# Gated layers: rotary table and scales loaded in the phase before, sine products, root and first expansion moved ahead

**Trace summary.** The page is one execution under the profiler, slowest core; times in us unless marked ns, Lnnn a source line. Parts: engine busy times, 40 slices in busy tenths (PEclk is TensorE's granted clock), DMA queues, the critical chain, the costliest instruction groups (busy, mean ns, idle before and its releaser), DMA issues. The chain is left out here.

```text
span 2432.0 us, 30695 instructions
## 1 busy us (share of the span) xinstructions
PE 2141.4 (88%) x10652; PEld 1160.0 (48%) x10652; DVE 1377.3 (57%) x2694; ACT 1033.5 (42%) x1756; POOL 1354.5 (56%) x743
## 2 busy tenths in 40 slices
PE   6999999999696978999999997668989989889896
PEld 3444444444373744444444443335555555555554
DVE  5566666675387635666666752265464544545443
ACT  2344444444383313444444441244445444454441
POOL 1378889889201013788898894165343464434421
PEclk8999999999797989999999998869999999999998
DMA  2000000000400000000000003221011111110101
GB/s 88 1 5 9 5 9 10 10 9 9 140 1 1 27 0 1 5 10 5 9 10 10 10 10 145 64 67 35 23 48 26 53 44 53 53 27 26 35 1 69
DMA packets 55841, 70.60 MB, mean 29 GB/s; under 512 B 19859, under 2 KB 30744, under 8 KB 55448
## 3 DMA queue, kind: packets, MB, share of 16 engines
q1 hardware_dynamic: 52444, 67.20, 9.0%
q10 hardware_dynamic: 3260, 1.64, 0.2%
HBM read 39.32 MB, written 12.58 MB: 21 GB/s over the span
## 5 line engine op out<-in xcount | busy, mean ns | idle before, releaser
L505 POOL TENSOR_TENSOR att_psum_p<-att_probs,att_psum_p 128x1024 f32<-128x1024 f32 (+1 forms) x342 | 811.0, 2371 | 106.8 <-ACT att_probs L548 65.9
L601 DVE TENSOR_REDUCE att_mx<-att_ring 128x1 f32<-128x400 f32 (+1 forms) x1024 | 527.4, 567 | 345.7 <-PE att_ring L672 344.8
L548 ACT ACTIVATE att_probs<-att_st 128x1024 f32<-128x1024 f32 (+1 forms) x416 | 417.1, 1023 | 385.3 <-PE att_st L695 294.6
L713 PE MATMUL att_av<-att_probs,att_v 128*64 128x512 f32 (+1 forms) x1664 | 404.0, 610 | 0.0
L672 PE MATMUL att_ring<-att_k_hi,att_q_hi 64*128 64x400 f32 (+1 forms) x1024 | 271.0, 422 | 51.9 <-DVE att_q_lo L588 28.6
L1808 POOL TENSOR_TENSOR l_raw<-l_raw,l_rden 128x512 f32<-128x512 f32 x128 | 133.1, 1041 | 241.0 <-DVE l_rden L1767 240.9
L672 PEld LDWEIGHTS att_ring<-att_k_hi,att_q_hi 64*128 64x128 f32 x1024 | 140.0, 187 | 248.5 <-DVE att_mx L601 122.7
L695 PE MATMUL att_st<-att_q_hi,att_kd_hi 64*128 64x512 f32 (+1 forms) x832 | 197.3, 428 | 2.2 <-ACT att_v L540 1.4
L713 PEld LDWEIGHTS att_av<-att_probs,att_v 128*64 128x64 f32 (+1 forms) x1664 | 103.6, 138 | 180.5 <-issue 152.5
L1662 ACT ACTIVATE l_raw<-l_raw,l_low 128x256 f32<-128x256 f32 x256 | 127.9, 500 | 130.4 <-DVE l_low L1759 129.4
L695 PE MATMUL att_st<-att_q_lo,att_kd_hi 64*128 64x512 f32 (+1 forms) x832 | 182.1, 397 | 0.0
(11 more groups left out here) (228 smaller groups left out, 3563.9 us busy)
## 6 DMA issues: line engine op xcount, KB each, us to landing
l_t_sin<-l_raw SPq DMA_DIRECT2D x256, 64.0 KB, 2.0
o_scratch<-att_o_sb SPq DMA_DIRECT2D x32, 256.0 KB, 2.4
l_table<-in_c_rotary_dram SPq DMA_DIRECT2D x8, 1024.0 KB, 5.5
fold_o<-o_scratch SPq DMA_DIRECT2D x4, 1024.0 KB, 6.7
out_o<-o_scratch SPq DMA_DIRECT2D x4, 1024.0 KB, 9.5
all_wqkv<-in_L_ffn_wqkv_dram SPq DMA_DIRECT2D x2, 1536.0 KB, 9.7
l_w<-in_L_ffn_w_dram SPq DMA_DIRECT2D x2, 1364.0 KB, 6.4
load_xin<-in_x_dram SPq DMA_DIRECT2D x4, 512.0 KB, 7.1
```

Of the source, the lines that this page charges most:

```text
L505: pool.tensor_tensor(psum_p[0:rows, g % 2, :, :], probs[0:rows, n % PBUFS, :, :], a[0:rows], ALU.add).then_inc(summed, 1)
L548: act.activation(probs[0:rows, n % PBUFS, :, :], st[0:rows, n % 2, :, :], ACT.Exp, scale=DH ** -0.5).then_inc(exped, 1)
L601: dve.reduce_max(mx[:, g % 2, 4 * h + u, t:t + 1], ring[:, (r + h) % RINGS, 0:MCOLS[t][1]], AX.X).then_inc(ring_read, 1)
L713: last = pe.matmul(av[halves[h], :], v[0:rows, kt, cols], probs[0:rows, n % PBUFS, h, :], start=kt == 0, stop=kt == KT - 1)
```

**Timings so far.**

- time, median of 3 runs: 2431.42 us (2429.78 to 2437.29)
- profiled execution, its own time: 2434.13 us
- its span: 2432.0 us
- TensorE busy: 2141.4 us (88%)
- VectorE busy: 1377.3 us (57%)
- ScalarE busy: 1033.5 us (42%)
- GpSimd busy: 1354.5 us (56%)

**Task.**

```python
DIM, DEPTH, HEADS, DIM_HEAD, WINDOW = 256, 2, 8, 64, 128
INNER, HID = 512, 682

def _layer(x, wqkv, qs, ksc, wo, lg, lb, w1, b1, w2, b2):
    b, n, _ = x.shape
    h = shift_token(x)                      # second half of the channels comes from the token before
    q, k, v = jnp.split(h @ wqkv, 3, axis=-1)
    q, k, v = (to_heads(q), to_heads(k), to_heads(v))
    q = l2norm(q) * qs                      # t / max(|t|, 1e-12) per head
    k = l2norm(k) * ksc
    q, k = rotary_xpos(q, k)                # q*cos*scale + rotate_half(q)*sin*scale; k with 1/scale
    o = local_attention(q, k, v)            # windows of 128, each looks at itself and the one before
    x = x + o.transpose(0, 2, 1, 3).reshape(b, n, INNER) @ wo
    h = shift_token(x)
    mu = h.mean(-1, keepdims=True)
    var = h.var(-1, keepdims=True)
    h = (h - mu) / jnp.sqrt(var + 1e-05) * lg + lb
    a, g = jnp.split(h @ w1 + b1, 2, axis=-1)
    return x + (a * jax.nn.gelu(g, approximate=False)) @ w2 + b2
```

**Modification.** Five things change. The first chunk's table and all 12 scale vectors are loaded in the output phase, into tiles that live through both phases, and that phase waits for them at its end instead of right after the issue. In the gated phase the other small loads and the first layer's weights are issued after the turning transfers of the first pass; ScalarE scales the first table at the start of the pass, and the waits for small loads move to the first pass's end. GpSimd splits the first rows before it clears the carried keys and values. On VectorE four sine products instead of two stand ahead of the layer norm's reciprocal, the fifth stands between the two steps of the affine part, and the sixth comes right behind the affine part; ScalarE takes the variance's root after unit 3 instead of unit 4. In `MIDDLE` the first expansion stands ahead of the first spread.

```diff
@@ output_phase, sync
             sp.wait_ge(spilled, 16 * NCH)
+            sp.wait_ge(constants.loaded, 16 * LOADED)
@@
-NLOADS = 38
+NLOADS = 7 * LAYERS
+LOADED = 5 + LAYERS * 2 * 2 * 3
-SINES_AT = [(4, 5), (6,), (7,)] + [()] * (UNITS - 3)
+SINES_AT = [(6,), (7,)] + [()] * (UNITS - 2)
-MIDDLE = [("V", 0), ("V", 1), ("V", 2), ("V", 3), ("B", 0), ("E", 0), ("B", 1), ("E", 1), ("B", 2), ...
+MIDDLE = [("V", 0), ("V", 1), ("V", 2), ("V", 3), ("E", 0), ("B", 0), ("B", 1), ("E", 1), ("B", 2), ...
@@ layers_phase, sync
-            for dst, src, kw in loads:
-                sp.dma_start(dst, src, **kw).then_inc(small_in, 16)
-            load_wo(0)
-            load_w1(0)
-            load_w2(0)
             for c in range(LAYERS * NCH):
                 if c:
                     sp.wait_ge(qk_done, UNITS * c)
-                sp.dma_start(table[:, :, :], cst["tables"][:, :, c % NCH * CH:(c % NCH + 1) * CH]).then_inc(table_in, 16)
+                if c:
+                    sp.dma_start(table[:, :, :], cst["tables"][:, :, c % NCH * CH:(c % NCH + 1) * CH]).then_inc(table_in, 16)
...
                         sp.dma_start(t_sin[r:r + HALF, j % TURNS, :], raw[src:src + HALF, j, :]).then_inc(turned_in[j % TURNS], 16)
+                if c == 0:
+                    load_wo(0)
+                    load_w1(0)
+                    for l in range(LAYERS):
+                        load_small(l)
+                    load_w2(0)
@@ scalar
-                    if b is not None:
-                        scale_table(f, lf)
+                    scale_table(f, lf)
...
-                        if b is not None and j == 4:
+                        if b is not None and j == 3:
                             root_variance(b)
...
-                    if b is None:
-                        act.wait_ge(small_in, 16 * NLOADS)
-                        scale_table(f, lf)
...
+                    if first:
+                        act.wait_ge(small_in, 16 * NLOADS)
                     act.activation(kr[:, :, 0:WIN], kr[:, :, CH:KW], ACT.Copy).then_inc(kv_moved, 1)
@@ vector
-                    for j in range(TURNS // 2):
+                    for j in range(TURNS):
                         sine(f, lf, j)
...
                         dve.scalar_tensor_tensor(hn[:, k, :], hn[:, k, :], ln_g[:, lb, k:k + 1], std[:, :], ALU.mult, ALU.mult).then_inc(scaled, 1)
+                    if f is not None:
+                        sine(f, lf, TURNS)
...
-                    for j in range(TURNS // 2, TURNS):
-                        sine(f, lf, j)
+                    if b is None:
+                        sine(f, lf, TURNS)
+                    sine(f, lf, TURNS + 1)
                     dve.wait_ge(norm_done, f + 1)
@@ gpsimd
+            split_rows(0, 0)
             zero_carried()
-            split_rows(0, 0)
@@ Constants.load
-        sp.wait_ge(self.loaded, 64)
+        sp.dma_start(self.cst["table"][:, :, :], self.cst["tables"][:, :, 0:CH]).then_inc(self.loaded, 16)
+        scales = self.cst["scales"]
+        for l in range(LAYERS):
+            for i, n in enumerate(("L1_ffn_q_scale", "L1_ffn_k_scale")):
+                sv = self.a[n][l].rearrange("(p a) -> p a", a=1)
+                for r in (0, DH):
+                    sp.dma_start(scales[r:r + DH, l, i, 0:1], sv).then_inc(self.loaded, 16)
+                    sp.dma_start(scales[r:r + DH // 2, l, i, 1:2], sv[DH // 2:DH]).then_inc(self.loaded, 16)
+                    sp.dma_start(scales[r + DH // 2:r + DH, l, i, 1:2], sv[0:DH // 2]).then_inc(self.loaded, 16)
```

More of the change, by code:

```diff
@@ L1246 @@
 KW = CH + WIN
+LOADED = 5 + LAYERS * 2 * 2 * 3
 PARTS = [(k, term) for k in range(DT) for term in ((0, 0), (1, 0), (0, 1))]
 TURNS = 4
-SINES_AT = [(4, 5), (6,), (7,)] + [()] * (UNITS - 3)
-MIDDLE = [("V", 0), ("V", 1), ("V", 2), ("V", 3), ("B", 0), ("E", 0), ("B", 1), ("E", 1), ("B", 2), ("E", 2), ("B", 3), ("B", 4), ("E", 3), ("B", 5), ("E", 4), ("B", 6), ("E", 5), ("B", 7)]
+SINES_AT = [(6,), (7,)] + [()] * (UNITS - 2)
+MIDDLE = [("V", 0), ("V", 1), ("V", 2), ("V", 3), ("E", 0), ("B", 0), ("B", 1), ("E", 1), ("B", 2), ("E", 2), ("B", 3), ("B", 4), ("E", 3), ("B", 5), ("E", 4), ("B", 6), ("E", 5), ("B", 7)]
 RING_USES = [("P", j) for j in range(UNITS)] + [step for step in MIDDLE if step[0] != "E"] + [("O", m) for m in range(DT)]
@@ L1278, in layers_phase @@
         ln_b = s.sb("ln_b", [P, LAYERS, DT])
-        scales = s.sb("scales", [P, LAYERS, 2, 2])
-        table = s.sb("table", [P, 4, CH])
+        scales, table = cst["scales"], cst["table"]
         raw = s.sb("raw", [P, UNITS, CH])
@@ L1386, in load_w2, with load_small @@
                 sp.dma_start(w2[0:LASTH, HT1 - 1, :], a["L1_ffn_w2"][l, (HT1 - 1) * P:HID1, :]).then_inc(w2_in, 16)
[L1388 to L1396, removed]
+            def load_small(l):
                 for i in range(2):
                     bv = a["L1_ffn_b1"][l, i * HID1:(i + 1) * HID1]
-                    loads += [(b1[:, l, i, 0:HT1 - 1], bv[0:(HT1 - 1) * P].rearrange("(k p) -> p k", p=P), slow),
-                              (b1[0:LASTH, l, i, HT1 - 1:HT1], bv[(HT1 - 1) * P:HID1].rearrange("(p a) -> p a", a=1), {})]
+                    sp.dma_start(b1[:, l, i, 0:HT1 - 1], bv[0:(HT1 - 1) * P].rearrange("(k p) -> p k", p=P), **slow).then_inc(small_in, 16)
+                    sp.dma_start(b1[0:LASTH, l, i, HT1 - 1:HT1], bv[(HT1 - 1) * P:HID1].rearrange("(p a) -> p a", a=1)).then_inc(small_in, 16)
                 for t, n in ((b2, "b2"), (ln_g, "ln_g"), (ln_b, "ln_b")):
-                    loads.append((t[:, l, :], a["L1_ffn_" + n][l].rearrange("(k p) -> p k", p=P), slow))
-            assert len(loads) == NLOADS
-            for dst, src, kw in loads:
-                sp.dma_start(dst, src, **kw).then_inc(small_in, 16)
-            load_wo(0)
-            load_w1(0)
-            load_w2(0)
+                    sp.dma_start(t[:, l, :], a["L1_ffn_" + n][l].rearrange("(k p) -> p k", p=P), **slow).then_inc(small_in, 16)
             for c in range(LAYERS * NCH):
@@ L1606, in scale_table @@
             def scale_table(c, l):
-                act.wait_ge(table_in, 16 * (c + 1))
+                if not (isinstance(c, int) and c == 0):
+                    act.wait_ge(table_in, 16 * c)
                 for i in range(2):
@@ L1694, in body @@
                 if f is not None:
-                    dve.wait_ge(table_in, 16 * (f + 1))
-                    for j in range(TURNS // 2):
+                    if not (isinstance(f, int) and f == 0):
+                        dve.wait_ge(table_in, 16 * f)
+                    for j in range(TURNS):
                         sine(f, lf, j)
@@ L1775, in body @@
                             finish(FINISH_AT.index(u))
+                    if first:
+                        dve.wait_ge(small_in, 16 * NLOADS)
                     for m in range(DT):
@@ L1784, in _ @@
             dve.sem_inc(y_done, DT)
-            dve.wait_ge(small_in, 16 * NLOADS)
             iterations(dve, body)
@@ L1920, in gated_layers @@
            "sel_t": s.sb("sel_t", [P, UNITS, P], F32R), "mask": s.sb("mask", [P, 2 * WIN]),
-           "mask_first": s.sb("mask_first", [P, 2 * WIN]),
+           "mask_first": s.sb("mask_first", [P, 2 * WIN]), "scales": s.sb("scales", [P, LAYERS, 2, 2]),
+           "table": s.sb("table", [P, 4, CH]),
            "ident": ident, "tables": a["c_rotary"]}
```

**Outcome.** The kernel now needs 1.6% less time.

| | before | after |
|---|---|---|
| time, median of 4 runs | 2432.43 us (2429.78 to 2437.29) | 2394.43 us (2393.46 to 2396.95) |
| profiled execution, its own time | 2434.13 us | 2393.95 us |
| its span | 2432.0 us | 2391.8 us |

The ratio is 0.9843, with a 95% interval of 0.9825 to 0.9861: 38 us faster, where 65 were forecast and the range ended at 2384 us.

A forecast was written before the change was run, and what follows sets the result against it. It took TensorE as the limit in the gated layers' seven full passes and latency in the first pass; 24.5 + 1 (first pass) + 37 + 2 (full passes) = 65 us saved, so 2367 us, range 2358 to 2384 us.

The forecast's parts named there:

- 25.5 us from the first pass: First pass: GpSimd's rotation starts 24.5 us sooner, and moving the two memsets behind the row split saves 1 us.
- 39 us from the seven full passes: Full passes: 37 us from TensorE's closed hole and restored clock, 2 us from a wait the earlier root removes.
- The step that failed: Full passes: earlier root and fewer sine products ready the inverse some 2 us earlier, closing TensorE's hole before the first spread.
- strongest case for the other side: Late turned rows stall TensorE some 5 us more per full pass, output phase ends later: about 2441 us; slower: 0.01.
- the 30 us that it names for the output phase: Output phase, in the case for the other side: its packed transfer queue delays its end by 30 us.
- the clock's term: Full passes: the lowered granted clock behind TensorE's hole costs 1.7 us per pass and should vanish.
- the hole's: Full passes: TensorE's idle time before the first spread closes, counted at 3.6 us per pass.
- The two clearings behind the row split: First pass: moving two memsets of 0.53 us each behind the row split saves 1 us.
- thirteen: Output phase: thirteen extra transfers have 50 us to land and are charged nothing.

**Why the prediction was wrong.**

**Forecast 2367 us, measured 2394.43 us; the sign was right and the size was not.** The forecast took 25.5 us from the first pass and 39 us from the seven full passes. The first pass gave some 21 us and the full passes some 16: 15.4 in the six periods from one full pass to the next (99.50 instead of 102.07 us each) and 0.5 behind them.

**The main cause of what was measured.** Two parts of the change make the kernel faster, and a third takes much of it back. The first chunk's table and scales, loaded a phase ahead, with the turning transfers first in the queue: with these and the row split alone the kernel took 2409.12 us against 2431.81. The first expansion ahead of the first spread: with the change complete but for this order it took 2428.44 us instead of 2394.43. The new order of the sine products, four of them ahead of the layer norm's reciprocal and two between its later steps, costs 29 us: with only their old order put back the kernel took 2365.10 us, almost the forecast.

**The step that failed.** The forecast said: "The root comes about 2.8 us sooner, two sine products leave the path between the two reciprocals, and the inverse should be ready some 2 us earlier, so the hole closes." In the second full pass the inverse was ready 1.9 us later, 29.79 us after ScalarE's first copy of the pass instead of 27.93 (2.1 us later on average over the seven). TensorE waited in front of the first expansion and the first spread for 26.2 us in the seven passes together, where it had waited 25.7: the one hole of 3.6 to 3.7 us became two, of 1.1 and 2.6 us on average. Three things were wrong in it.

- *A wait put at nothing.* The root came 4.2 us sooner (9.44 instead of 13.64 us after the first copy), more than forecast, but the sine product of unit 3 now stood between it and the reciprocal, and that product waits for rows that four transfers turn. For the first pass the forecast counted 2 us from a unit's copy to its turned rows, the landing time of one transfer, and in the full passes it counted nothing. The queue issues a unit's four transfers in some 2.5 us and takes the units one after another, so unit 3, copied at 1739.76, was there only at 1745.95. The reciprocal began 13.22 us after the first copy, 3.8 us after the root was ready; in the old order of the sine products, with the same early root, it began at 9.48.
- *A path that did not get shorter.* Two sine products (units 2 and 3) left the stretch between the two reciprocals, and two others (units 4 and 5) came in.
- *A cost that was not in the sum.* Before, GpSimd sat idle for 9.28 us waiting for the third sine product, and in that time VectorE did the layer norm (timeline of the kernel before):

```profile
1780.57 2.00 POOL L1805 TENSOR_TENSOR l_raw<-l_raw,l_t_sin 128x512 f32<-128x512 f32 x1 [9.28 <-DVE l_t_sin L1686]
```

With the sine products ahead GpSimd has work then, and the norm's elementwise operations beside it took 1236, 996 and 1258 ns instead of 749, 480 and 745: 3.0 us more for the six of a pass. Splitting the inverse took 0.9 us less, as GpSimd was now idle there. The stretch from the start of the norm's reciprocal to the ready inverse went from 14.27 to 16.27 us, averaged over the seven passes.

The forecast's strongest case for the other side named the stall for late rows, at 5 us a pass; in front of the first expansion it measured 1.1 us on average. It was given a chance of 0.01 to come out slower and no place in the sum, and its 2441 us come out only without the 30 us that it names for the output phase.

**How the 29 us divide.** With GpSimd held back in each full pass until the norm was done the kernel took 2385.48 us, 9 us less than with the whole change, and the norm's three operations 835, 477 and 742 ns. In the second full pass it then took 14.56 us from the start of the reciprocal to the ready inverse, as with the sine products in their old order (14.54), but it still started 3.7 us later than there. So the reciprocal's late start is what is left for the remaining 20 us; that is read from these traces, and no run took the late start out by itself. The Trainium skill's page "SBUF — State Buffer" (section "Who interferes with whom") says that VectorE and GpSimd share a pair of ports under an exclusive lock, that a VectorE operation with two SBUF inputs contends with a GpSimd operation that reads SBUF, and that a `tensor_scalar` can contend too. The traces agree in that these three groups were stretched beside GpSimd and short without it, and the reciprocal, with one input, kept its 3.34 to 3.35 us beside GpSimd.

**What held: the clock comes back.** The forecast put 3.6 us of idle and 1.7 us of lowered clock on each full pass, the clock's part from one pass (0.71 for 3 us and 0.83 for 5). The same matmuls took 1.9 us less in a period, and the mean granted clock over six periods went from 0.97 to 1.00; it stayed at 1.00 behind the two holes of six of the seven passes and fell in one. So the clock's term was right and the hole's was not. With the sine products' old order TensorE waits at most 0.35 us in either place, and a period is 95.54 us: 6.5 us under the period of before, where the forecast had 5.6. Also held: the earlier root removed a wait of TensorE for ScalarE's squares, 0.7 us in each full pass; the forecast counted 2 us for it in all, and it was 4.9 us.

**The first pass: 25.5 us forecast, about 21 measured.** The rotation started 4.7 us after the first copy and not 2, again because a unit takes four transfers: 2.7 us. Its eight units took 25.6 us instead of 24.5. Between the last rotated unit and the first masked score lay 3.5 us instead of 0.7, since the spreads, which began when the inverse was ready at 1580.91, took until 1588.86. The attention behind them ran at a clock of 0.96 over 50 us instead of 0.91; by an estimate from these two numbers that gave some 2.5 us back. The two clearings behind the row split brought the first copy 0.9 us forward, as forecast. The output phase gained 25 transfers, one for the table and 24 for the scales, where the forecast counted thirteen. That they would not lengthen it held: GpSimd's first operation of the gated phase comes 58.44 us after the output phase's first product, before it was 58.42.

**The root.** Taken alone it was worth 12.4 us with two sine products ahead (2377.45 to 2365.10 us), and about 3 us of the gated phase with four ahead, where the wait for unit 3 swallows it.

**What to carry to other kernels.**

Before an operation is moved ahead of a critical one on the same in-order engine, take the time at which its own input lands from the trace, issue pace of the queue included: here four transfers of 0.6 us each for a unit, and 6.2 us from the copy of unit 3 to its sine product. Count what a new order moves into a critical stretch as well as what it moves out: here two sine products left and two came in. An engine's idle time beside the critical chain may be what keeps that chain fast, so filling it has a price to be looked for in the durations of its neighbours. Where several changes of order come together, try each alone: of the four tried here one took back 29 us of the others' 67.

**What the runs showed that was not expected.**

- Holding GpSimd back for about 4 us in each full pass made the kernel 9 us faster, with no work taken out.
- Two TensorE holes of 0.86 and 2.58 us with some 3 us of matmuls between them left the granted clock at 1.00; one of 3.6 us was followed by 0.71 for 3 us and 0.83 for 5, and one of 6.5 us by 0.50 and 0.73. Taken over all passes: behind single holes of 3.6 us and more the clock fell every time; behind single holes of 2.2 to 2.7 us it fell in 3 of 7 passes with the root alone put back (in two of these seven a wait of 0.3 or 0.6 us stood ahead of the hole) and in 3 of 3 with GpSimd held back; behind the change's two holes in 1 of 7; behind single holes of 1.0 to 1.7 us never. Whether the two holes did better because they were two, because the longer one was shorter, or by where they fell is not shown.
- With the root alone put back the output phase's first product came 7.4 us later than with the whole change, in code that is the same. Only one execution was profiled; its kernel's four runs (2400.89 to 2404.26 us) all lie above the change's four (2393.46 to 2396.95 us). No run here says why; differences of a few us between kernels are better read from the phase's own stretch than from the total.
